# A graph layer: the dense stage inside the edge loop, and an output stage with diagonal matrices

### What is the reference?

```python
up0, up1 = h0 @ W_up0, einsum('ncx,cd->ndx', h1, W_up1)
r = silu(silu(silu(edge_rbf @ M1) @ M2) @ M3)
tpw = (r @ M4).reshape(-1, 4, C)
x0, x1 = up0[snd], up1[snd]
m0e = tpw[:, 0] * x0 * sh0 + tpw[:, 3] * einsum('ecx,ex->ec', x1, sh1) * inv3
m1e = tpw[:, 1] * x0 * sh1 + tpw[:, 2] * x1 * sh0
msg0, msg1 = segment_sum(m0e, rcv), segment_sum(m1e, rcv)
A0, A1 = msg0 @ W_lin0, einsum('ncx,cd->ndx', msg1, W_lin1)
vv = sum(A1 * A1, -1)
B0 = c0*A0 + c1*A0*A0 + c2*vv + c3*A0**3 + c4*A0*vv
B1 = (d0 + d1*A0 + d2*A0*A0 + d3*vv)[..., None] * A1
o0, o1 = B0 @ WB0 + h0 @ Wsc0, B1 @ WB1 + h1 @ Wsc1
n0 = (o0 - mean(o0, 0)) * rsqrt(var(o0, 0) + eps) * gamma0 + beta0
n1 = o1 * rsqrt(mean(sum(o1*o1, -1) / 3, 0) + eps) * gamma1
out = layernorm(x + concat([n0, n1]))
```

### What does the change do?

The body of the edge loop has 8 groups. From its fourth iteration on, each iteration also does one chunk of the dense stage (2 x 64 nodes, of which three iterations earlier the last edges were expected); its operations are spread over the steps of the body. Indices and harmonics come by small loads of half a body instead of whole arrays and copies by ScalarE. The statistics of o are taken chunk by chunk. The preparation works out whether a group lies behind the chunk that needs it, and adds a pass if one does. The output stage is unrolled over its 25 tiles and works through statistics in pairs of tiles; components 0 and 1 are scaled by VectorE and added by GpSimd, and for components 2 and 3 TensorE adds o times a scaled diagonal and x times the identity. The parts of x come in five loads, two of them early.

```diff
+UN = 8
+LAG = 3
+NC = UN * 8
+CHUNKS = -(-N // (2 * NC))
...
             def _(act):
...
+                def step(i, pp):
+                    hidden(p + 1, ring, 0)
+                    if dense and pp == 1:
+                        act.wait_ge(mlp_product, p * 3 + 5)
+                        copy_a(i - LAG)
+                    hidden(p + 1, ring, 1)
                     if not first(g):
+                        move(g - 1, 1)
+                    if dense and pp == 1:
+                        polynomials(i - LAG)
+                    if dense and pp == 3:
+                        act.wait_ge(mlp_product, p * 3 + 6)
+                        copy_o(i - LAG)
+                    hidden(p + 1, ring, 2)
+                    move(g, 0)
+                    if dense and pp == 0:
+                        copy_sums(i - LAG, i * UN)
+                    if dense and pp == 3:
+                        measure_o1(i - LAG)
...
             def _(dve):
...
+                def iteration(i):
+                    for b in range(UN):
+                        step(i, b)
+                        if not first(i, LAG):
+                            if b == 4:
+                                poly_start(i - LAG)
+                                poly_middle(i - LAG)
+                                poly_end(i - LAG)
+                            if b == 7:
+                                measure_o0(i - LAG)
...
             def _(pe):
...
+                def linear(j, last=False):
+                    pe.wait_ge(sums_copied, j + 1)
+                    if not last and not first(j):
+                        pe.wait_ge(o_copied, j)
+                    pe.sem_inc(tile_gate, 1)
+                    o = linear_ps(last)
+                    for h in range(2):
+                        for s in range(2):
+                            for m in range(2):
+                                weight = (LIN1_LO if h else LIN0_LO, LIN1_HI)[m]
+                                done = nc.tensor.matmul(o[halves[s], m, h, :], wts[halves[m], weight, 0:C],
+                                                        sums[halves[m], h, s * NC:(s + 1) * NC],
+                                                        start=True, stop=True)
+                    done.then_inc(a_ready, 1)
...
+                def step(i, pp):
+                    layers_ahead(p + 1, ring, 0)
+                    radial(p, pp % 2, 0)
+                    layer_wait(p + 1, ring, 1)
+                    if dense and pp == 1:
+                        linear(i - LAG)
+                    layer(p + 1, ring, 1)
                     if not first(g):
+                        folding(g - 2, 0)
+                        segment_sum(g - 1, 2 * pp - 1 if pp else UN - 1)
+                    layer_wait(p + 1, ring, 2)
+                    if dense and pp == 3:
+                        outputs(i - LAG)
+                        pe.wait_ge(o_ready, i - LAG + 1)
+                        pe.sem_inc(tile_gate, 1)
+                    layer(p + 1, ring, 2)
+                    radial(p, pp % 2, 1)
                     if not first(g):
+                        folding(g - 1, 1)
+                    segment_sum(g, 2 * pp)
...
+        nc.gpsimd.dma_reset(range(gathered[0].num, gathered[-1].num + 1))
+        for s in [*gathered, *per_pass]:
             nc.gpsimd.sem_clear(s)
...
 def finish(...)
...
+            for q in range(PAIRED):
+                for n, g in enumerate(tiles_of(q)):
+                    statistics(g)
+                    if q and n == 0:
+                        inverses(q - 1)
+                if q % 2 == 0 and q // 2 + 1 < X_PARTS:
+                    scale_part(q // 2 + 1)
+                if q:
+                    shifts(q - 1)
+                moments(q)
...
+            pe.wait_ge(diag_made, 1)
+            for g in range(NTILES):
...
+                if g >= BANKS:
+                    pe.wait_ge(res_made, g - BANKS + 1)
                 vector = y_ps[:, b, :, C:F].rearrange("p s (c k) -> p k s c", k=3)
+                for k in range(POOL_COMPS, COMP):
+                    nc.tensor.matmul(vector[:, k - 1], o_of(g, k), diag[:, :], start=True, stop=False)
+                    nc.tensor.matmul(vector[:, k - 1], x_of(g, k), ident[:, :], start=False, stop=True)
+                pe.wait_ge(y_made, g + 1)
+                for k in range(POOL_COMPS):
                     last = nc.tensor.transpose(vector[:, k - 1] if k else y_ps[:, b, :, 0:C], y[:, b, k, :],
                                                ident[:, :])
                 last.then_inc(y_turned, 1)
```

More of the change, by code:

```diff
@@ L46 @@
 TBLOCK = 101
-assert USED - LAST_I * U == 3 and HALF % CH == 0 and NTILES % RING == 0 and CHUNKS % 2 == 0 and UPCHUNKS % 2 == 0 and GROUPS % TBLOCK == 0
-LAST_FULL = (N - HALF) // P
-LAST_ROWS = N - HALF - LAST_FULL * P
+assert USED - ITERATIONS * UN == 3 and CHUNKS - 2 == ITERATIONS - LAG and LAST_TILES <= HALF_TILES and NTILES % RING == 0 and UPCHUNKS % 2 == 0 and GROUPS % TBLOCK == 0
+LAST_NODES = [min(max(N - (CHUNKS - 1) * 2 * NC - s * NC, 0), NC) for s in range(2)]
+SET_NODES = [(CHUNKS - 1) * NC + n for n in LAST_NODES]
+PER_TILE = P // NC
+X_PARTS = NTILES // RING
+EARLY_PARTS = 2
+POOL_COMPS = 2
+BANKS = 8
 UP_A, UP_B, M2D, M3D, WB0D, WB1D, SC0D, SC1D, LIN0_LO, LIN1_LO, LIN1_HI = range(11)
@@ L202, in _ @@
                 load(c)
[L203 to L207, removed]
+            for q in range(2):
+                sp.dma_start(rbf_first[:, q, :], rbf[q]).then_inc(first_loaded, 16)
+            sp.dma_start(idx_first[:, :, :], src[:, 0:2 * HALF_TILES].rearrange("p (h t) -> p h t", h=2))\
+              .then_inc(first_loaded, 16)
+            sp.dma_start(sh_first[:, :, :, :], sh[:, 0:2 * HALF_TILES, :].rearrange("p (h t) k -> p h t k", h=2))\
+              .then_inc(first_loaded, 16)
+            sp.wait_ge(first_loaded, 64)
+            for b in range(OUTRING):
+                sp.wait_ge(stored[b], 16 * -(-(UPCHUNKS - b) // OUTRING))
+            for n in range(EARLY_PARTS):
+                sp.dma_start(x_parts[n][:, :, :], x_sets[:, :, n * RING * P:(n + 1) * RING * P]).then_inc(x_part_loaded[n], 16)
         @block.tensor
@@ L372, in edge_phase, with linear_ps, output_ps @@
     columns_ps = shared_ps[:, 2 * P:2 * P + W]
+    node_ps = mlp_ps[:, :, SETCOLS:SETCOLS + 2 * NC].rearrange("p m (h n) -> p m h n", h=2)
+    last_ps = [radial_ps[:, b].rearrange("p (m t) f -> p m (t f)", m=2)[:, :, 0:2 * NC]
+               .rearrange("p m (h n) -> p m h n", h=2) for b in range(2)]
+    def linear_ps(last):
+        return last_ps[1] if last else node_ps
+    def output_ps(last):
+        return last_ps[0] if last else node_ps
     rbf_loaded = [sem(f"rbf_loaded{q}") for q in range(2)]
+    idx_loaded = [sem(f"idx_loaded{h}") for h in range(2)]
+    sh_loaded = [sem(f"sh_loaded{h}") for h in range(2)]
     gathered = [sem(f"gathered{b}") for b in range(U)]
-    idx_staged = sem("idx_staged")
+    x_loaded = sem("x_chunk_loaded")
+    x_last_loaded = sem("x_last_loaded")
     gather_gate = sem("gather_gate")
     tile_gate = sem("tile_gate")
-    x_all_loaded = sem("x_all_loaded")
     mlp_product = sem("mlp_product")
@@ L415, in _, with load_rbf @@
[L415 to L420, removed]
+                def load_rbf(p, ring):
+                    if not first(p, 4):
+                        sp.wait_ge(mlp_product, p * 3 - 5)
+                    sp.dma_start(rbf_t[:, ring, :], rbf[bass.ds(p, 1), :, :].rearrange("a r c -> r (a c)"))\
+                      .then_inc(rbf_loaded[ring], 16)
@@ new lines, in iteration @@
+                def iteration(i):
+                    for pp in range(UN // 2):
+                        load_rbf(i * (UN // 2) + pp + 2, pp % 2)
+                        if pp == 0 and not first(i, LAG):
+                            load_x(i - LAG)
+                        if pp == 1 and not first(i):
+                            load_edges(i, 1)
+                        if pp == UN // 4 + 1:
+                            if isinstance(i, int) and i == ITERATIONS - 1:
+                                load_edges(i + 1, 0, LAST_TILES)
+                            else:
+                                load_edges(i + 1, 0)
@@ L422, in _ @@
+                for i in range(LAG):
+                    iteration(i)
+                with sp.Fori(LAG, ITERATIONS - 1) as i:
+                    iteration(i)
+                iteration(ITERATIONS - 1)
+                sp.dma_start(x_t[:, 1], x_sets[:, :, (CHUNKS - 1) * NC:CHUNKS * NC]).then_inc(x_last_loaded, 16)
+                load_x(CHUNKS - 2)
+                sp.wait_ge(x_loaded, 16 * (CHUNKS - 1))
             @block.scalar
             def _(act):
-                def stage(i, b):
-                    nc.scalar.copy(idx[:, b, :], src_all[:, bass.ds((i * U + b) * G, G)]).then_inc(idx_staged, 1)
@@ L428, in restage, with hidden @@
[L428 to L435, removed]
+                def hidden(p, ring, layer):
```

(271 more changed lines are left out.)

615 lines of the change are left out of this document (243 added, 372 removed).

### What did one profiled run look like?

One profiled execution on the slowest core, in us unless ns is written; L12 is line 12 of the kernel. 1 busy time (PEld: TensorE's weight loads), 2 busy tenths in 40 slices (PEclk: granted clock), 3 DMA queues, 4 the chain that ended last, 5 costly groups with the idle time before them and its releaser, 6 DMA issues. The chain is left out here.

```text
span 2212.2 us, 69563 instructions
## 1 busy us (share of the span) xinstructions
PE 1735.5 (78%) x25025; PEld 1224.1 (55%) x25025; DVE 1514.3 (68%) x2769; ACT 688.1 (31%) x1659; POOL 1558.9 (70%) x1688
## 2 busy tenths in 40 slices
PE   5877877787778778778787787787787777877795
PEld 5555555555555555555555555555555555555583
DVE  4766666676666666666666666666667666666577
ACT  3232222232222222222222222222222222222278
POOL 4777777777777777777777777777777777777202
PEclk8999999999999999999999999999989999999795
DMA  9333333433333334333333433333343333333103
GB/s 353 112 111 111 111 112 110 140 111 112 112 112 110 112 111 142 110 111 111 112 111 111 141 111 112 111 112 110 112 141 112 110 111 110 112 111 110 39 1 116
DMA packets 118831, 256.41 MB, mean 116 GB/s; under 512 B 31394, under 2 KB 63740, under 8 KB 118172
## 3 DMA queue, kind: packets, MB, share of 16 engines
q0 software_dynamic: 78496, 211.81, 33.3%
q1 hardware_dynamic: 38732, 34.48, 4.7%
q10 hardware_dynamic: 1584, 9.86, 1.1%
HBM read 243.08 MB, written 12.95 MB: 116 GB/s over the span
## 5 line engine op out<-in xcount | busy, mean ns | idle before, releaser
L482 POOL DMA_INDIRECT xg<-up_table,idx x1612 | 1525.9, 947 | 515.0 <-issue 487.6
L647 PE MATMUL sum_ps<-prod,shot 128*32 128x128 f32 (+1 forms) x12896 | 552.1, 314 | 416.4 <-DVE prod L546 416.4
L647 PEld LDWEIGHTS sum_ps<-prod,shot 128*32 128x32 f32 x12896 | 433.4, 113 | 462.2 <-DVE prod L546 455.5
L540 DVE TENSOR_TENSOR prod<-radial_ps,xg 128x512 f32<-128x512 f32 x403 | 278.4, 691 | 504.2 <-DMA xg<-up_table,idx 494.3
L444 ACT ACTIVATE quarters<-sum_ps 128x256 f32<-128x256 f32 x403 | 154.9, 384 | 1137.5 <-PE sum_ps L647 1137.5
L628 PE MATMUL radial_ps<-m,r 64*128 64x256 f32 x3224 | 476.1, 415 | 0.0
L543 DVE TENSOR_TENSOR prod<-radial_ps,xg 128x768 f32<-128x768 f32 x403 | 381.6, 947 | 0.0
L546 DVE TENSOR_TENSOR prod<-radial_ps,xg 128x768 f32<-128x768 f32 x403 | 381.6, 947 | 0.0
L628 PEld LDWEIGHTS radial_ps<-m,r 64*128 64x128 f32 x3224 | 288.9, 194 | 139.6 <-issue 118.6
L524 DVE TENSOR_TENSOR shot<-shared_ps,sh_all 128x512 f32<-128x512 f32 x403 | 278.4, 691 | 69.4 <-DVE shared_ps L512 43.2
L436 ACT ACTIVATE hid<-mlp_ps 128x512 f32<-128x512 f32 x404 | 241.3, 597 | 252.2 <-PE mlp_ps L612 188.0
(11 more groups left out here) (108 smaller groups left out, 577.1 us busy)
## 6 DMA issues: line engine op xcount, KB each, us to landing
xg<-up_table,idx POOLq DMA_INDIRECT x1612
rbf_t<-in_rbf SPq DMA_DIRECT2D x200, 64.0 KB
xin<-in_x_pairs SPq DMA_DIRECT2D x10, 640.0 KB, 8.8
up_table<-up_out ACTq DMA_DIRECT2D x10, 640.0 KB, 7.5
x_all<-in_x_sets SPq DMA_DIRECT2D x4, 1600.0 KB, 7.5
out<-res SPq DMA_DIRECT2D x48, 128.0 KB, 1.7
sh_all<-in_sh ACTq DMA_DIRECT2D x1, 3232.0 KB, 11.6
dst_i<-in_dst SPq DMA_DIRECT2D x1, 808.0 KB, 6.1
```

The costliest lines, as they stand in the source:

```text
L482: nc.gpsimd.indirect_dma_start(out=xg[:, b, t, :], out_offset=None, in_=up_table[:, :], in_offset=bass.IndirectOffsetOnAxis(ap=idx[:, b, t ...
L540: nc.vector.tensor_tensor(o[:, :, 0:5:4, :], rad[:, :, 0:2 * C].rearrange("p t (s c) -> p t s c", c=C), rows[:, :, 0:C].unsqueeze(2).broad ...
L647: last = nc.tensor.matmul(o, shot[:, b, tile, harmonic, :], terms, start=(tile, harmonic, quarter) in STARTS, stop=(tile, harmonic, quarte ...
```

### How long did it take before?

| | |
|---|---|
| time, median of 3 | 2214.88 us |
| profiled execution, its time | 2214.28 us |
| its span | 2212.2 us |
| PE, DVE, ACT, POOL busy | 1735.5, 1514.3, 688.1, 1558.9 us |
| POOL, indirect DMA of L482, 1612 of them | 1525.9 us busy, 515.0 us idle before, of which 487.6 us issue |
| mean granted clock of PE | 0.946 |

### What happened to the run time?

Change in run time: -3.3%.

The changed kernel takes 2142.12 us (median of 8 runs, 2141.10 to 2143.59), the kernel before 2214.55 us beside it (8 runs). The ratio is 0.9673, with a 95% interval of 0.9663 to 0.9684. The profiled execution took 2140.51 us, its span is 2138.6 us, against 2212.2 us before.

What follows compares the result with a forecast made beforehand. GpSimd's gathers, 1.25 us each, were taken to pace the edge loop, with dense work hidden in other engines' waits. The sum 2215 - 80 - 2 - 4 + 9 + 3 gave about 2141 us, range 2124 to 2162.

Steps and rivals of the forecast that it cites:

- nearly free where it was put: Edge loop: dense work of 2 to 3 us a body on VectorE and TensorE fits their waits; loop keeps its pace.
- -80 us for the dense stage: Dense stage behind the edge loop: removing it as a stage by itself saves about 80 us.
- +9 for the last chunks' chain behind the last group: After the edge loop: the last chunk's dense chain behind the last group adds roughly 9 us.
- +3 for the longer reset: After the edge loop: a longer reset of semaphores adds roughly 3 us.
- -2 at the start: Start of the edge loop: its wait for the index copies goes, saving about 2 us.
- -4 in the norm scales: Norm scales: two long squarings are lost, saving 4 to 5 us, entered in the sum as 4.
- nothing in the output stage: Output stage: nearly no gain expected, so no term for it in the sum.
- the -74 that the sum adds up to: Whole kernel: terms -80, -2, -4, +9 and +3 take 2215 us to about 2141 us.
- The step that VectorE's waits for gathered rows leave 10 us in a body of eight groups: Edge loop: VectorE waits 1.25 us a group for gathered rows, leaving 10 us a body for dense work.
- The way to a slower end that the prediction named: Edge loop: dense steps lengthen the three engines' cycle beyond the gathers, 0.2 us a group, 85 us, to 2225 us; slower 0.06.
- 41 us before and 40 after: Output stage of 25 tiles: 41 us, 1.64 us a tile, before the change and 40 us expected after.
- TensorE at half clock as what could bind: Output stage: TensorE goes from four transposes to four matmuls and two transposes a tile, which at half clock could bind.

### Why was the prediction right?

**The main cause.** The dense stage behind the loop, 79.9 us by itself, is gone, and the loop that took its work is no longer than it was: 2015.8 us from the first gather to the end of the last, against 2016.8 before. It has that room because GpSimd's indirect gathers set its pace, 1.25 us each, 5.0 us a group, and nothing but issue lies between them. With the dense work taken out of the loop alone, the kernel took 2138.6 us instead of 2142.1, and the gathers the same 2015.7 us; with VectorE's polynomials, most of its share, done twice, 2143.2 us. So the work is nearly free where it was put, as forecast, and nearly the whole gain of 72 us is that stage less the 8.5 us of the chain that the last chunks still need.

**The terms of the sum.** Forecast were -80 us for the dense stage (measured -79.9), +9 for the last chunks' chain behind the last group (+8.5), +3 for the longer reset (+1.2), -2 at the start (-0.7 there, and -0.2 up to the last addition), -4 in the norm scales (-2.5: the two squarings, 5.8 us, are gone, but merging the statistics of 49 chunks costs 3.0 us that the sum left out), and nothing in the output stage (0.0). The small misses cancel: -73.6 us in the span, against the -74 that the sum adds up to. The agreement within 1 us is partly luck.

**The room in the loop was overrated.** The step that VectorE's waits for gathered rows leave 10 us in a body of eight groups does not hold. With VectorE's polynomials done six times, 10.2 us more in each iteration, the kernel took 2461.2 us: 6.8 of the 10.2 us showed, so the changed kernel has 3.4 us to spare for one such block, although its VectorE waits 7.1 us an iteration for rows. With the 2.1 us of dense work that VectorE already does there, the room was about 5.5 us, not 10. TensorE stood idle for up to 10.2 us during such a block, and VectorE then waited for TensorE's folds, 5.8 us an iteration instead of 1.9; the two need part of each other's waits. How much of this TensorE's lower granted clock made, 0.84 instead of 0.96, stays open. The forecast held because the dense work is small, 2.1 us of VectorE and 1.5 us of TensorE an iteration. The way to a slower end that the prediction named, a cycle of the three engines longer than the gathers (0.2 us a group, which over 403 groups is 81 us and not 85), did not come with the work as it was put in; with the polynomials six times, such a cycle did come.

**The output stage: right by its sum, wrong by its reason.** It was put at 41 us before and 40 after, with TensorE at half clock as what could bind. It took 45.3 us in both: 41 us is what the stage before took up to its last result (40.9 us), and 4.4 us of stores come behind that. That nothing was gained came out by luck. TensorE did not bind: working with hardly a pause, it was granted 1.00, 2.4 GHz, after the first microseconds, where it had 0.50, 1.2 GHz, before. The computing did get shorter: the last result was done 36.9 us into the stage instead of 40.9. The stores gave that back. The new node order makes each store two pieces of 64 rows from 64 partitions, which held SyncE's queue, the one that issues the stores, for 0.61 us instead of 0.33 and landed after 2.4 us instead of 1.7; 50 of them ended 8.4 us behind the last result, where the old ones had ended 4.4 us behind it. With the stores alone put back into the old form, each from 128 partitions to 128 successive rows, the stage took 41.1 us and the kernel 2136.2 us. Whether the queue or the DMA engines held the new form back is not shown, since both were busier with it. The Trainium skill says, in "DMA: Bandwidth & Descriptors", section "Rules for kernel authors", to use one transfer of 128 partitions rather than two to disjoint halves of the partitions, since both go through the same DMA engines. The runs agree as far as they go: a tile's two stores of 64 partitions each gave way to two of 128, and the stage ended 4.2 us sooner; one store in place of two was not run.

### What carries over to other kernels?

Where one queue sets a loop's pace and every other engine waits on it, work from a later stage can ride in the loop for next to nothing, as the 79.9 us of the dense stage did here; look for a queue whose idle time is all issue. But an engine's waits are not all room: two engines that feed each other cannot both spend theirs, so put in small pieces, and find the edge by repeating the added work until the time moves. When a stage's engines are sped up, look at its last microseconds: if only stores are left there, the form of the stores is the next limit, and a new order of rows chosen for another stage may have set it.

### What was not expected of the hardware?

A store of the same 128 KB held SyncE's queue for 0.61 us when it came from 64 partitions with two rows each, to two separate blocks of 64 rows, and for 0.33 us when it came from 128 partitions to 128 successive rows in the kernel before (0.45 us in the median with that form in the changed kernel, where the stores followed each other more closely). In the middle of the output stage the DMA engines were busy 0.86 of the time at 202 GB/s with the first form and 0.60 at 206 GB/s with the second. The granted clock of TensorE rose to 1.00 in a stage where it had been 0.50 throughout, once two kinds of matmuls kept it busy for 4.66 to 5.00 us of every 5 (from 2098 to 2123 us), so the additions moved to TensorE cost it hardly any time: a tile's four matmuls and two transposes came every 1.11 us, where four transposes alone had taken 1.09 us.
